# Cross attention of a decoder layer as one straight list of jobs, with its first inputs loaded earlier and one multiplication on VectorE

### What does this kernel compute?

```python
# x [2, 2048, 512]; ctx [2, 77, 512]; mask [2, 2048, 77]; 16 heads of 32
def layer(x):
    x = layernorm(x + tree_attention(x))      # causal softmax over similarities of tree paths, @ Wo
    x = layernorm(x + cross_attention(x, ctx, mask))
    return layernorm(x + ffn(x))              # ternary weights, rows quantised to 8 bits, silu(gate) * up

def cross_attention(query, ctx, mask):
    q = heads(query @ Wq + bq); k = heads(ctx @ Wk + bk); v = heads(ctx @ Wv + bv)
    scores = where(mask == 0, -1e9, q @ k.T / sqrt(32))
    return merge(softmax(scores) @ v) @ Wo + bo
```

### What was edited?

Batch 0's four units now come first, then batch 1's, as a straight list without a loop; the jobs of a phase are in a new order, with a round robin of three banks for the narrow products, and the last two units are mixed in a list of their own. Unit 0's context and inverse sums are loaded while tree attention works on item 5, and scaled near its end. The last inversion of sums moves into the cross-attention list. The multiplication of the probabilities by the inverse sums moves from GpSimd to VectorE.

```diff
+                if (j, c) != (ITEMS - 1, QC - 1):
+                    sp.wait_ge(stores, (j * QC + (c + 1)) * 32)
+                    sp.sem_inc(stored.sem, 1)
...
-                invert(j)
-            load_tree_context(core, sp, 0, 0)
+                invert_denominators(core, sp, j)
+                if j == QUADS:
+                    load_tree_context(core, sp, 0, 0)
             for c in range(QC):
                 store(ITEMS - 1, c)
-            invert(ITEMS - 1)
-            sp.wait_ge(inverse_stored.sem, inverse_stored.done(ITEMS - 1))
...
             def at(j, n, more):
+                if not more and n == len(STEPS) + DEN_LAG:
+                    scale_tree_context(nc, core, dve, 0)
...
-                if n == len(STEPS) + AHEAD - 1:
+                if more and n == len(STEPS) + AHEAD - 1:
                     invert(j)
...
+def invert_denominators(core, sp, j):
+    rows = core.den_d.rearrange("(j h) (e t) -> j (h e) t", h=4, t=4 * core.S // P)
+    sp.wait_ge(core.inverse_stored.sem, core.inverse_stored.part(j, 0))
+    sp.dma_start(core.packed[:], rows[j]).then_inc(core.packed_loaded, 16)
+    sp.wait_ge(core.inverted.sem, core.inverted.done(j))
+    sp.dma_start(core.inverse_d.rearrange("(j h) (e t) -> j (h e) t", h=4, t=4 * core.S // P)[j], core.packed[:])\
+      .then_inc(core.inverse_stored.sem, 16)
...
 def load_tree_context(core, sp, b, c):
+    sp.wait_ge(core.inverse_stored.sem, core.inverse_stored.done(b * QUADS + QUADS - 1))
     sp.dma_start(core.tree_cT[:], core.ctxT_d[b * QUADS:(b + 1) * QUADS].rearrange(
         "m p (i t) -> i p m t", t=CH)[c]).then_inc(core.tree_cT_loaded, 16)
+    inverses = core.inverse_d.rearrange("(b m h) (i a t) -> b i h a m t", b=core.B, h=4, a=1, t=CH)
+    for h in range(INVERSE_LOADS):
+        sp.dma_start(core.tree_inv[DH * h:DH * h + DH], inverses[b, c, h].broadcast_to([DH, ND, CH]))\
+          .then_inc(core.tree_inv_loaded, 16)
+def scale_tree_context(nc, core, dve, u):
+    dve.wait_ge(core.tree_cT_loaded, 16 * (u + 1))
+    dve.wait_ge(core.tree_inv_loaded, 16 * INVERSE_LOADS * (u + 1))
+    nc.vector.tensor_tensor(core.tree_cT[:], core.tree_cT[:], core.tree_inv[:], ALU.mult)\
+      .then_inc(core.tree_ctx_scaled, 1)
...
-        banks = {"scores": (0,) * NT, "softT": (0,) * NT, "weigh": (4,) * NT,
-                 "out2": (5, 6, 7, 5), "out": (6, 7, 5, 6), "turn": (7, 5, 6, 7), "query": (5, 6, 7, 6)}
...
-        def phase(soft_of, other, end_of_last, next_one, next_of_soft):
-            s, o = soft_of, other
-            out2 = [("out2", o, t) for t in range(NT)] if end_of_last is not None else [None] * NT
-            end = [("norm2", o), ("store", o, end_of_last)] if end_of_last is not None else []
-            first = [("out", o, t) for t in range(NT)] if next_one is not None else [None] * NT
-            cap, norm1 = [("cap", o)] if any(first) else [], [("norm1", o)] if any(first) else []
-            load = [("load", s, next_of_soft)] if next_of_soft is not None else []
-            turned = [("turn", o, t) for t in range(NT)] + [("bias", o)] if any(first) else []
-            query = [("query", o, m) for m in range(QUADS)] if any(first) else [None] * QUADS
-            if next_one is None:
-                return [("scores", s, 0), out2[0], ("exp", s, 0), ("scores", s, 1), out2[1], ("exp", s, 1),
-                        ("invert", s, 0), ("scores", s, 2), out2[2], ("exp", s, 2), ("invert", s, 1),
-                        ("scores", s, 3), out2[3], ("exp", s, 3), ("invert", s, 2), ("softT", s, 0)] + end + [
-                            ("weigh", s, 0), ("softT", s, 1), ("invert", s, 3), ("out2", s, 0), ("weigh", s, 1),
-                            ("softT", s, 2), ("out2", s, 1), ("weigh", s, 2), ("softT", s, 3), ("out2", s, 2),
-                            ("weigh", s, 3), ("out2", s, 3), ("norm2", s), ("store", s, end_of_last)]
-            jobs = [("scores", s, 0), out2[0], out2[1], ("exp", s, 0), ("invert", s, 0), ("scores", s, 1), out2[2],
-                    ("softT", s, 0), out2[3], ("exp", s, 1), ("invert", s, 1), ("scores", s, 2)]
-            jobs += end + cap + [("exp", s, 2), ("invert", s, 2), first[0], ("softT", s, 1), first[1], first[2],
-                                 ("weigh", s, 0), first[3], ("softT", s, 2), ("weigh", s, 1)]
-            jobs += load + norm1 + [("scores", s, 3)] + turned + [("weigh", s, 2)]
-            jobs += [("exp", s, 3), query[0], ("invert", s, 3), query[1], ("softT", s, 3), query[2], query[3],
-                     ("weigh", s, 3)] + ([("scale", s)] if load else [])
-            return [job for job in jobs if job]
+        def start():
+            return [("scale", 0), ("load", 0), ("cap", 0)] + [("out", 0, t) for t in range(NT)] + [
+                ("norm1", 0), ("unpack",)] + [("turn", 0, t) for t in range(NT)] + [
+                    ("query", 0, 0), ("query", 0, 1), ("load", 1), ("scale", 1), ("query", 0, 2), ("query", 0, 3),
+                    ("cap", 1), ("bias", 0)]
+        def phase(u):
+            jobs = [("scores", u, 0), ("out2", u - 1, 1), ("exp", u, 0), ("softT", u - 1, 3), ("invert", u, 0),
+                    ("out2", u - 1, 2), ("weigh", u - 1, 3), ("scores", u, 1), ("exp", u, 1), ("out2", u - 1, 3),
+                    ("norm2", u - 1), ("store", u - 1), ("invert", u, 1), ("out", u + 1, 0), ("out", u + 1, 1),
+                    ("softT", u, 0), ("out", u + 1, 2), ("weigh", u, 0), ("out", u + 1, 3), ("norm1", u + 1),
+                    ("softT", u, 1), ("out2", u, 0), ("scores", u, 2), ("weigh", u, 1)]
+            jobs += [("turn", u + 1, t) for t in range(NT)]
+            jobs += [("exp", u, 2), ("invert", u, 2), ("scores", u, 3), ("query", u + 1, 0), ("query", u + 1, 1),
+                     ("load", u + 2), ("scale", u + 2), ("query", u + 1, 2), ("exp", u, 3), ("softT", u, 2),
+                     ("invert", u, 3), ("query", u + 1, 3), ("weigh", u, 2), ("cap", u + 2), ("bias", u + 1)]
+            return [job for job in jobs if job[1] >= 0]
+        def close(u):
+            return [("scores", u - 1, 0), ("exp", u - 1, 0), ("out2", u - 2, 1), ("invert", u - 1, 0),
+                    ("softT", u - 2, 3), ("out2", u - 2, 2), ("weigh", u - 2, 3), ("scores", u - 1, 1),
+                    ("out2", u - 2, 3), ("norm2", u - 2), ("store", u - 2), ("exp", u - 1, 1), ("softT", u - 1, 0),
+                    ("invert", u - 1, 1), ("out", u, 0), ("weigh", u - 1, 0), ("out", u, 1), ("out", u, 2),
+                    ("out", u, 3), ("norm1", u), ("softT", u - 1, 1), ("out2", u - 1, 0), ("scores", u - 1, 2),
+                    ("turn", u, 0), ("turn", u, 1), ("turn", u, 2), ("turn", u, 3), ("scores", u - 1, 3),
+                    ("exp", u - 1, 2), ("query", u, 0), ("query", u, 1), ("query", u, 2), ("exp", u - 1, 3),
+                    ("invert", u - 1, 2), ("softT", u - 1, 2), ("invert", u - 1, 3), ("query", u, 3),
+                    ("scores", u, 0), ("weigh", u - 1, 1), ("scores", u, 1), ("exp", u, 0), ("invert", u, 0),
+                    ("out2", u - 1, 1), ("weigh", u - 1, 2), ("exp", u, 1), ("invert", u, 1), ("softT", u - 1, 3),
+                    ("out2", u - 1, 2), ("softT", u, 0), ("scores", u, 2), ("weigh", u - 1, 3), ("weigh", u, 0),
+                    ("exp", u, 2), ("scores", u, 3), ("invert", u, 2), ("out2", u - 1, 3), ("softT", u, 1),
+                    ("exp", u, 3), ("bias", u), ("invert", u, 3), ("out2", u, 0), ("weigh", u, 1), ("softT", u, 2),
+                    ("norm2", u - 1), ("store", u - 1), ("out2", u, 1), ("weigh", u, 2), ("softT", u, 3),
+                    ("out2", u, 2), ("weigh", u, 3), ("out2", u, 3), ("norm2", u), ("store", u)]
         assert B == 2 and NT == 4 and QUADS == 4
-        course = Course([
-            ([("load", 0, 0), ("scale", 0), ("cap", 0)] + [("out", 0, t) for t in range(NT)] + [("load", 1, 0), ("norm1", 0)]
-             + [("turn", 0, t) for t in range(NT)] + [("bias", 0)] + [("query", 0, m) for m in range(QUADS)]
-             + [("scale", 1)], 1),
-            (phase(0, 1, None, 0, 1), 1),
-            (phase(1, 0, 0, 1, 1) + phase(0, 1, 0, 1, 2), CHUNKS - 2),
-            (phase(1, 0, CHUNKS - 2, CHUNKS - 1, CHUNKS - 1), 1),
-            (phase(0, 1, CHUNKS - 2, CHUNKS - 1, None), 1),
-            (phase(1, 0, CHUNKS - 1, None, None), 1),
-        ])
-        LAST = (len(course.segments) - 1, len(course.segments[-1][0]) - 1)
+        course = start() + [job for u in range(UNITS - 2) for job in phase(u)] + close(UNITS - 1)
...
+        robin_bank = {k: 5 + n % 3 for n, k in enumerate(robin)}
...
+                if kind == "unpack":
+                    sp.wait_ge(core.numer_stores, B * QUADS * CHUNKS * 32)
+                    invert_denominators(core, sp, B * QUADS - 1)
+                elif kind == "load":
+                    u = job[1]
+                    b, c = divmod(u, CHUNKS)
+                    if u:
+                        kept["dve"].wait(sp, k, ("out", u - 1, NT - 1))
```

(176 more changed lines are left out.)

125 lines of the change are left out of this document (61 added, 64 removed).

### What did one profiled run look like?

The page is one execution under the profiler, slowest core; times in us unless marked ns, Lnnn a source line. Parts: engine busy times, 40 slices in busy tenths (PEclk is TensorE's granted clock), DMA queues, the critical chain, the costliest instruction groups (busy, mean ns, idle before and its releaser), DMA issues. The chain is left out here.

```text
span 1803.6 us, 39761 instructions
## 1 busy us (share of the span) xinstructions
PE 1591.4 (88%) x16225; PEld 856.2 (47%) x16254; DVE 1368.0 (76%) x1556; ACT 974.7 (54%) x1166; POOL 309.8 (17%) x324
## 2 busy tenths in 40 slices
PE   7988759999999999995779988999898769999997
PEld 5766634444444444441354554555444434444443
DVE  2877539999999999995366584675766579999995
ACT  1555549999999999994122322323223244454552
POOL 2211000000000000000122222322311204344344
PEclk9999979999999999997889999998999889999999
DMA  7566382542533425332220321312300135545444
GB/s 246 157 193 187 93 215 70 117 101 52 126 77 83 102 56 132 83 93 53 80 47 28 98 66 32 97 41 58 97 24 1 36 85 120 117 107 119 114 105 85
DMA packets 213372, 171.02 MB, mean 95 GB/s; under 512 B 100043, under 2 KB 173771, under 8 KB 213221
## 3 DMA queue, kind: packets, MB, share of 16 engines
q1 hardware_dynamic: 209381, 156.23, 33.8%
q0 software_dynamic: 3840, 12.59, 2.3%
HBM read 105.33 MB, written 42.47 MB: 82 GB/s over the span
## 5 line engine op out<-in xcount | busy, mean ns | idle before, releaser
L872 ACT ACTIVATE probs<-psum 128x1024 f32<-128x1024 f32 (+3 forms) x640 | 532.2, 914 | 55.4 <-PE psum L810 30.9
L915 DVE TENSOR_TENSOR sums<-sums,probs 128x2048 f32<-128x2048 f32 (+2 forms) x224 | 414.6, 1851 | 20.3 <-ACT probs L872 1.1
L806 PE MATMUL psum<-queryT,keyT 128*32 128x512 f16 (+3 forms) x5120 | 339.6, 349 | 24.8 <-DMA value<-v_d 15.0
L822 PE MATMUL psum<-probs,value 128*32 128x512 f32 (+3 forms) x2560 | 297.3, 529 | 17.4 <-ACT numer L878 15.1
L806 PEld LDWEIGHTS psum<-queryT,keyT 128*32 128x32 f16 x5120 | 151.2, 97 | 221.5 <-issue 103.8
L1512 PE MATMUL psum<-ternaryT,xqT 128*128 128x512 bf16 x1011 | 226.3, 381 | 16.3 <-DMA xqT<-xq 12.8
L1543 ACT ACTIVATE hid<-psum,undo 128x512 f32<-128x512 f32 x128 | 87.4, 684 | 156.9 <-PE psum L1512 156.9
L1512 PEld LDWEIGHTS psum<-ternaryT,xqT 128*128 128x128 bf16 x1024 | 100.4, 98 | 138.4 <-DMA xqT<-xq 13.2
L1275 POOL TENSOR_TENSOR rstd<-moments,eps 128x4 f32<-128x4 f32 x16 | 3.2, 198 | 800.8 <-DVE moments L1327 800.8
L391 PE MATMUL psum<-w_vz,xT 128*128 128x296 f32 x512 | 134.0, 415 | 5.7 <-ACT xT L469 5.7
L1181 PE MATMUL psum<-xw_o,tree_ctxT 128*128 128x512 f32 x256 | 118.7, 614 | 19.3 <-DVE tree_ctxT L1336 19.3
(11 more groups left out here) (116 smaller groups left out, 2106.3 us busy)
## 6 DMA issues: line engine op xcount, KB each, us to landing
keyT<-feat_d SPq DMA_DIRECT2D x128, 128.0 KB, 3.0
queryT<-feat_d SPq DMA_DIRECT2D x64, 256.0 KB, 4.7
xs<-in_x SPq DMA_DIRECT2D x8, 1024.0 KB, 6.3
v_d<-vs SPq DMA_DIRECT2D x32, 256.0 KB, 6.2
feat_d<-featT SPq DMA_DIRECT2D x8, 1024.0 KB, 4.4
value<-v_d SPq DMA_DIRECT2D x32, 256.0 KB, 5.8
ctxT_d<-numer SPq DMA_DIRECT2D x32, 256.0 KB
tree_ctxT<-ctxT_d SPq DMA_DIRECT2D x8, 1024.0 KB, 5.8
```

The source lines that it names most:

```text
L806: last = nc.tensor.matmul(to[k:k + 32, e, q0:CH], keyT[:, kt // NT, h, keys:keys + 32], queryT[:, qc, h, q0:CH], start=True, stop=not diag ...
L822: last = nc.tensor.matmul(psum[32 * h:32 * h + 32, NUM, q0:CH], value[:, kt // NT, kt % NT, 32 * h:32 * h + 32], probs[n % RING][:, h, q0:CH],
L872: nc.scalar.activation(probs[n % RING][:, 2 * u:2 * u + 2, q0:CH], places(n, u)[:, :, q0:CH], ACT.Exp, scale=1.0 / DEPTH).then_inc(exped.s ...
L915: nc.vector.tensor_tensor(into[:, :, q0:CH], other[:, :, q0:CH], tile[:, :, q0:CH], ALU.add)\
```

### How fast was the old version?

| what | value |
|---|---|
| median of 3 runs | 1806.98 us (1803.02 to 1809.59) |
| profiled execution | 1805.8 us, its span 1803.6 us |
| mean granted TensorE clock | 0.962 |
| busy over the span | TensorE 1591.4, VectorE 1368.0, ScalarE 974.7, GpSimd 309.8 us |
| busy from 858 to 1425 us (567 us, cross attention) | TensorE 491.29, VectorE 358.66, ScalarE 150.57, GpSimd 135.97 us; granted clock 0.94 |
| busy from 905 to 1345 us (440 us, its middle) | TensorE 390.46, VectorE 285.68 us; granted clock 0.95 |
| TensorE's waits late in cross attention | 2.78 us ahead of 1399.87 us, 3.15 us ahead of 1407.78 us, 3.24 us ahead of 1413.66 us |
| waits of TensorE for the first norm (L1210 for L1341) | 8 waits, the longest 5.8 us, in the first unit |
| VectorE's additions and subtractions of 128x1232 (L1352, L1357) | median 1.44 us, 32 of each |

### Faster or slower?

The edit saved 4.9% of the run time.

The changed kernel takes 1718.19 us (median of 4 runs, 1717.92 to 1718.66) against 1807.1 us of the kernel before beside it (4 runs, 1803.02 to 1809.59): a ratio of 0.951, with a 95% interval of 0.9493 to 0.9528. It is 88.9 us faster, more than twice what was forecast, and outside the range. Its profiled execution took 1718.32 us, span 1716.4 us, at a mean granted clock of 0.975.

The account below looks back on a forecast made before the run. The prediction took TensorE to bound cross attention and summed 16 (gap) + 20 (multiplication waits) + 6 (norm) + 4 (close) - 4 (VectorE's queue) = 42 us saved, giving 1765 us, range 1742 to 1788.

Parts of the forecast that it names:

- TensorE bounds cross attention, and the gain lies in its idle time: Cross attention, 858 to 1425 us: TensorE sets the pace, busy 491 of 567 us against VectorE's 359; its standstills matter.
- The early load saves 16 us: Gap ahead of cross attention: unit 0 loaded and scaled during tree attention removes about 16 of TensorE's 19.3 us wait.
- The waits ahead of the transposes of the probabilities shrink by 20 of 35 us: Inside cross attention: TensorE's 35.0 us of waits for GpSimd's multiplication lose 20 us through VectorE and the new order.
- The norm's waits fall by 6 us: Of 15.5 us waiting for the first norm, 5.8 in the first unit stay; the moved output product saves 6 us.
- those of the close by 4 us: Last two units, now mixed: waits of 2.8, 3.2 and 3.2 us in a row shrink by 4 us.
- Matmul work stays the same, so idle time is all that goes: TensorE in cross attention: matmul work unchanged; the change matters only where TensorE stands still and in the gap ahead.
- VectorE's longer queue gives back about 4 us: Cross attention: VectorE gains 46 us of work, and its in-order queue can hold up scores and residuals, costing about 4 us.

### Why was the prediction right in direction and too small?

**The main cause of the measured outcome is the order of the jobs inside a unit's phase, in the opening and in the close.** With that order alone put back in the changed kernel it took 1784.6 us instead of 1718.2: 66.4 of the 88.9 us. The early load is worth 17.5 us (1735.7 us with the first unit's context and inverse sums loaded late). Little is left for the rest: the changed kernel in the old order (1784.6 us) and the kernel before with the multiplication on VectorE (1810.0) lie 25.4 us apart, 17.5 of them for the early load, so about 8 us are the straight list, the new sequence of the units and the three banks in turn together. The straight list by itself gave 1804.1 beside 1809.1 us (0.2 to 5.6 us by the interval of the ratio); the other two were not tried by themselves. The move of the multiplication to VectorE contributes nothing: alone in the kernel before it gave 1810.0 beside 1809.1 us, and with it taken back the changed kernel ran in 1709.4 us, 8.8 us faster.

- *TensorE bounds cross attention, and the gain lies in its idle time.* Right for the most part: with the same matmul instructions, the stretch from its first product to its last shrank from 582.0 to 510.3 us, and 52.1 of the 71.7 us were idle time (75.7 to 23.6). The rest is told below.
- *The early load saves 16 us.* Right. The gap ahead of the first product fell from 19.3 to 2.3 us, the product began 15.3 us earlier, and undoing the load alone cost 17.5 us. The scaling of 2.28 us near the end of tree attention cost nothing that shows: the last sums are stored 1.7 us later than before (842.05 against 840.34 us), but the store ahead of the scaling was already as late (819.66 against 817.95 us), and without that scaling the last store came at 841.92.
- *The waits ahead of the transposes of the probabilities shrink by 20 of 35 us, because VectorE multiplies in 1.44 us instead of 2.25 without a hop, and because two products stand in between.* This is the step that failed. Its first reason was wrong, its second right in kind, and its size too small. The engine did not matter: with VectorE multiplying in the old order TensorE still waited 30.9 us. The transposes need the scaled probabilities and also the four banks, out of which VectorE first reads the next tile's scores; GpSimd's multiplication ran beside that read, VectorE's stands ahead of it, and from the sum to the transposes it takes 4.61 us instead of 4.18. What removed the waits is the order, and the timelines say how. The old order leaves 14 to 19 us between a tile's scores and the transposes of its probabilities, the new one 16 to 24 us, because the fourth tile's transposes move into the next unit's phase and the next unit's four output products stand ahead of the transposes of tiles 0 and 1, not of tiles 1 and 2. For a first tile the scaled probabilities used to be ready 14.0 us after the scores and 0.1 us ahead of the transposes; now they are ready after 11.3 us, 11.0 us ahead of them. All of the 35 us went, bar 1.4 us, and in the new order with the multiplication on GpSimd no wait for its 2.25 us is left.
- *Why the old order was too tight.* Part of it was VectorE's in-order queue: in a unit of the kernel before, the exponential of tile 0 ended at 971.02 us and its sum began at 974.13, behind a residual that could start only at 972.40, when its product was there. Moving two sums ahead of such residuals, with TensorE's order unchanged, gave 13.4 us (1793.6 beside 1807.0). The prediction didn't look at what stood ahead of the inversion. The new order also has one residual there instead of two, so the 66.4 us hold both effects, the greater distance and the shorter queue; the split between them was not tried beyond these 13.4 us.
- *The norm's waits fall by 6 us, those of the close by 4 us.* The first was undersized: of 15.5 us only the first unit's 5.8 us stayed, so 9.7 went. The close was not tried by itself; what it is worth stays open within the 66.4 us. Its three waits added up to 9.2 us before, and all the idle time left from 1300.8 us to the last product is 4.2 us, but the two stretches hold different jobs. The scores' waits for ScalarE's copies of the transposed probabilities, which the sum left out, fell from 9.0 to 2.1 us.
- *Matmul work stays the same, so idle time is all that goes.* This failed too: the sum put the busy time at nothing, and 19.7 us of it went, 17.5 of them by the order alone. TensorE's busy time fell with its waits, from 506.4 to 486.7 us for the same instructions, while the mean granted clock of the stretch rose from 0.94 to 0.98. The clock has two levels, and in the gap ahead of the first product, where TensorE executed nothing from 842 to 858 us, it was granted 0.50, that is 1.2 GHz. The transposes of the rows had a median of 421 ns before and 273 ns after; nothing in them was changed. Before, they stood behind waits of 0.95 and 1.71 us close together, and the granted clock was 0.51 from 1009.5 to 1013.0 us, while they ran; after, it was 1.00 from 1038.23 to 1040.20 us, over the same transposes without a wait. From 886.6 to 1300.8 us the new kernel was granted the full 2.4 GHz (1.00 in the profile).
- *VectorE's longer queue gives back about 4 us.* Right in kind, half the size: 8.8 us by the medians, 7.0 us of it inside cross attention by the traces. Its work grew by 46.1 us of multiplications, and the subtraction of the maximum grew too, because it now met GpSimd's bias addition in seven of 8 units: 4.67 us instead of 1.44 while that addition ran for 4.51 us. With the multiplication on GpSimd VectorE was busy 360.4 us instead of 414.2, and TensorE idle 14.6 us instead of 23.6.

The Trainium skill, "GPSIMD Engine Reference", section 4.1 (Engine selection), advises VectorE for elementwise work on a tile and calls GpSimd about twice as slow for two-input operations. For the single instruction the trace agrees in direction (1.44 against 2.25 us); for the time of the kernel the runs differ, and they decide: 1709.4 us with it on GpSimd, 1718.2 with it on VectorE. The Trainium skill, "GPSIMD Engine Reference", section 1 (Specifications), says that GpSimd's SBUF interfaces are shared with VectorE, with contention for instructions of two SBUF inputs. The stretched subtraction is such an instruction, and the trace agrees: 4.67 us beside the bias addition, 1.44 alone.

### What carries over to other kernels?

Where the bounding engine waits in every unit, list for each hand-over the distance between the job that starts the chain and the job that needs its end, and compare it with the chain's length, in-order queues included; moving whole jobs into the next unit's phase, as here, can remove nearly all of those waits at once (35.0 us to 1.4), and a lowered clock with them. Ask before moving an instruction to a faster engine what it will stand in line with there: an engine of slower instructions but with an empty queue can be the better place once the distance covers it. When a sum of waits is made, the slow instructions right behind the waits belong in it too.

### What was not expected of the hardware?

- Waits went with more lost time than their own length. Between the old and the new order in the same kernel, 46.5 us of the 64.1 us were idle time and 17.5 us were busy time: about 3 us of slower matmuls for every 8 us of waiting, in a kernel whose transposes behind the waits ran at a granted clock of 0.53.
- The first 43 us of cross attention ran slower once they began earlier: from the first product to the first scores it took 43.1 us at a granted clock of 0.84, before 40.4 us at 0.91 (both from the windows of the traces). The windows show where: both kernels began at the low level, and both fell back to it behind the wait of 5.8 us for the first norm. Before, it was 0.60 from 880 to 884 us and 1.00 from 884 to 888; after, 0.50 from 865 to 873 us, so that the first query products ran at it too. Why it lasted longer was not tried.
- Beside a bias addition of 4.51 us on GpSimd a VectorE subtraction took 4.67 us instead of 1.44. Where GpSimd's multiplication stood ahead of it in the queue, the mean of that subtraction over 32 was 1.47 us instead of 2.15, with the addition itself unchanged (4.58 us on average). But there the multiplication met another instruction of VectorE's, the second one of the mask's cap, which took 2.25 us instead of 0.32 in six of the 8 units: where a job starts decides what it collides with.
